# Four attention and expert layers on eight cores: the instruction order from one graph of steps, PSUM banks given out by that order, queries turned by transposes

**Profile.** The page is one execution under the profiler, slowest core; times in us unless marked ns, Lnnn a source line. Parts: engine busy times, 40 slices in busy tenths (PEclk is TensorE's granted clock), DMA queues, the critical chain, the costliest instruction groups (busy, mean ns, idle before and its releaser), DMA issues.

```text
span 364.6 us, 8723 instructions; the slowest of 8 cores (356.0 to 364.6 us)
## 1 busy us (share of the span) xinstructions
PE 309.5 (85%) x3337; PEld 230.3 (63%) x3364; DVE 226.3 (62%) x690; ACT 181.0 (50%) x364; POOL 73.3 (20%) x159
## 2 busy tenths in 40 slices
PE   6898849997798979998999979988998777779794
PEld 3334529874597829976796729756786354444494
DVE  5979756366956474586778464855995763352322
ACT  2465628783177523474327524564246373246273
POOL 9801025010351015010301015010401000010110
PEclk9699969999699969999999967999999999795799
DMA  7990001200068001200065000210085000000000
GB/s 195 313 268 18 2 3 58 68 8 2 1 207 288 2 2 48 72 14 2 2 175 174 2 2 29 64 42 2 0 256 210 2 3 2 0 0 2 2 1 7
DMA packets 11238, 23.18 MB, mean 64 GB/s; under 512 B 1773, under 2 KB 6718, under 8 KB 11070
## 3 DMA queue, kind: packets, MB, share of 16 engines
q1 hardware_dynamic: 10910, 22.50, 19.9%
q10 hardware_dynamic: 288, 0.13, 0.1%
HBM read 21.32 MB, written 1.25 MB: 62 GB/s over the span
## 4 chain that ended last, share of the span: by engine, by line
PE 62%; DVE 17%; issue 10%; ACT 8%; POOL 2%; another core or an unknown queue 0%; POOLq 0%; DVEq 0%; ACTq 0%
PE PS L1606 14%; PE PS L1620 9%; PE PS L722 8%; PE PS L697 6%; DVE NM L859 5%; PE PS L648 4%; ACT PT L809 4%; PE PS L627 3%; PE PS L349 2%; PE PS L1149 2%; PE PS L692 2%; DVE SEEN L856 2%; PE PS L738 1%; DVE XN L335 1%; PE PS L353 1%
## 5 line engine op out<-in xcount | busy, mean ns | idle before, releaser
L809 ACT ACTIVATE PT<-PS 128x1024 f32<-128x1024 f32 (+1 forms) x64 | 60.7, 979 | 20.2 <-PE PS L697 17.4
L1620 PE MATMUL PS<-W,H 128*128 128x128 f32 (+1 forms) x352 | 59.9, 279 | 0.5 <-DVE X L1488 0.3
L859 DVE TENSOR_REDUCE NM<-PS 128x1 f32<-128x512 f32 x80 | 52.5, 685 | 6.9 <-remote 5.0
L1606 PE MATMUL PS<-XNT,W 128*128 128x128 f32 (+1 forms) x384 | 53.3, 280 | 0.6 <-ACT XNT L1530 0.5
L648 PE MATMUL PS<-KOPS,QOP 128*128 128x512 bf16 x104 | 40.8, 399 | 13.2 <-DVE NM L859 5.9
L1620 PEld LDWEIGHTS PS<-W,H 128*128 128x128 f32 (+1 forms) x352 | 50.4, 193 | 2.2 <-ACT H L1539 0.4
L1606 PEld LDWEIGHTS PS<-XNT,W 128*128 128x128 f32 (+1 forms) x384 | 48.6, 191 | 2.0 <-issue 1.5
L1539 ACT ACTIVATE H<-PS,C 128x128 f32<-128x128 f32 x96 | 34.5, 367 | 13.0 <-PE PS L1606 5.9
L331 POOL TENSOR_TENSOR RSTD<-VE,MINUS_HALF 128x1 f32<-128x1 f32 x20 | 11.0, 565 | 134.7 <-DVE VE L326 134.7
L697 PE MATMUL PS<-QOP,KOPS 128*128 128x128 bf16 (+3 forms) x512 | 36.1, 217 | 1.6 <-ACT PT L809 1.1
L697 PEld LDWEIGHTS PS<-QOP,KOPS 128*128 128x128 bf16 x512 | 30.6, 98 | 9.1 <-DVE QOP L865 1.8
(11 more groups left out here) (222 smaller groups left out, 460.0 us busy)
## 6 DMA issues: line engine op xcount, KB each, us to landing
W<-in_we SPq DMA_DIRECT2D x16, 512.0 KB, 7.7
W<-in_we SPq DMA_DIRECT2D x8, 544.0 KB, 4.5
W<-in_we SPq DMA_DIRECT2D x8, 384.0 KB, 3.8
k_parts<-KPARTS SPq DMA_DIRECT2D x9, 128.0 KB, 1.7
KOPS<-k_parts SPq DMA_DIRECT2D x6, 192.0 KB
WA<-in_wattn SPq DMA_DIRECT2D x1, 1024.0 KB
KOPS<-k_parts SPq DMA_DIRECT2D x6, 128.0 KB
R<-in_rows SPq DMA_DIRECT2D x1, 648.0 KB
```

Of the source, the lines that this page charges most:

```text
L809: act.activation(filled(PT[:, u % 8, :]), filled(PS[u % 2 * 2][:, :]), ACT.Exp, scale=SCALE)\
L859: dve.tensor_reduce(m, x, AX.X, ALU.max).then_inc(*s["maxed"].plus(1))
L1606: ins = pe.matmul(bank(UPS[u % 3])[0:z, o:o + P], W[:, e, w:w + z], x, start=True, stop=True)
L1620: pe.matmul(bank(4 + r % 2)[:, 0:P], H[0:z, u % 4, j, :], W[0:z, e, down0 + c * P:down0 + (c + 1) * P], start=(c == 0), stop=(c == nch - 1 ...
```

**Old kernel.**

| what | value |
|---|---|
| time, median of 3 runs | 366.62 us |
| the profiled execution's own time | 366.37 us |
| its span on the slowest core | 364.6 us |
| spans of the 8 cores | 356.0 to 364.6 us |
| PE busy | 309.5 us (85%) |
| DVE busy | 226.3 us (62%) |
| ACT busy | 181.0 us (50%) |
| POOL busy | 73.3 us (20%) |
| chain that ended last | PE 62%, DVE 17%, issue 10%, ACT 8% |

**Reference program.**

```python
x = x + L0_xattn(layernorm(x), ctx_1024, mask)            # 16 heads of 8 features, 512 keys
x = x + L0_ffn(layernorm(x))                              # 8 experts, hidden 512, top 2 of 8 gates, gelu
x = x + L1_xattn(ctx_1024, layernorm(x))                  # key j seen if j // 4 <= i
x = x + L1_ffn(layernorm(x))                              # 8 experts, 352, gelu(x w1) * (x v1)
x = x + L2_xattn(layernorm(x), ctx_1024, masks)           # two masks
x = x + L2_ffn(layernorm(x))                              # 8 experts, 256, silu(x wg) * (x wu), sparsemixer gates
x = x + L3_xattn(layernorm(x), ctx_1024, ctx_1024)        # no mask
x = x + L3_ffn(layernorm(x))                              # conv of width 3, attention over its own 256 rows,
                                                          # then 8 experts, 512, relu, all experts by softmax
# each attention, for one head
scores = q @ k.T / sqrt(8)
attn = softmax(masked(scores))
out = (attn @ v)                                          # heads joined, then @ Wo.T
```

**Change tried.** The phases become one graph of steps for the whole kernel, and one list scheduler orders all five engines' queues from it: at each turn it takes the step that can begin first by the written durations, and among those the one with the longest way to the end. PSUM has eight banks with no fixed purpose: a step that needs one gets, when it is ordered, the free bank that was emptied longest ago, and TensorE waits for the step that emptied it. Scores can be three ahead of the maxima rather than two.

The queries are projected with the query on the partition, cut there into the repeated blocks of one bf16 tile HQ, and brought into the operand's rows by 4 bf16 transposes per 8 heads; the maxima go into the same tile and a second pass of transposes brings their rows, 8 heads at a time (before: 4 heads at a time, in 8 narrower transposes per 4 heads split by head parity, with two engines copying). A query bias is added by a second matmul on rows of ones. The keys of the first attention go by DMA through DRAM like those of the other three, where they were placed by matmuls. The keys of the last attention are transposed like the queries. The matmuls without use that stood behind the projections are gone; 24 short ones stand at the start. The experts' weights have ten slots instead of eight. The sums' results are copied, turned and divided 8 heads at a time rather than 4.

```diff
-LEADS = [8, 8, 8]
...
-WARM = [0, 2, 2, 2, 2, 2, 0, 2, 4]
...
+    def room(self, takes, bank_free, held):
+
+        when, found = 0.0, {}
+        for tenant, n in takes:
+            taken = [*held, *(b for mine in found.values() for b in mine)]
+            sets = [list(range(b, b + n)) for b in range(BANKS - n + 1) if not any(x in taken for x in range(b, b + n))]
+            if not sets:
+                return None, None
+            found[tenant] = min(sets, key=lambda mine: (max(bank_free[b] for b in mine), mine))
+            when = max([when] + [bank_free[b] for b in found[tenant]])
+        return when, found
+
...
+        free = dict.fromkeys(ON, 0.0)
+        begun, ended, known = {}, {}, {}
+        order = {e: [] for e in ON}
+        bank_free = [0.0] * BANKS
+        emptied_by = [None] * BANKS
+        held, places, emptied = {}, {}, {}
+        ready = [x for x in self.us if not left[x]]
+        while ready:
+            best = None
+            for step in ready:
+                e = ENGINE[step[0]]
+                begin = max([free[e]] + [ended[x] if x in self.behind[step] or e == "pe" and ENGINE[x[0]] == "pe" else known[x] for x in self.after[step]])
+                n = sum(k for _, k in self.takes[step])
+                if n:
+                    when = self.room(self.takes[step], bank_free, held)[0]
+                    if when is None:
+                        continue
+                    begin = max(begin, when)
+                want = way[step] + LEAD.get((step[0], *step[1:3]), LEAD.get(step[0], 0.0))
+                if best is None or (begin, -want) < best[:2]:
+                    best = begin, -want, step
+            assert best, ("no step can begin", ready)
+            begin, _, step = best
+            e = ENGINE[step[0]]
+            ready.remove(step)
+            for tenant, mine in self.room(self.takes[step], bank_free, held)[1].items():
+                for b in mine:
+                    held[b] = tenant
+                places[tenant] = mine
+                emptied[tenant] = [x for x in dict.fromkeys(emptied_by[b] for b in mine) if x and ENGINE[x[0]] != "pe"]
+            begun[step], ended[step] = begin, begin + self.us[step]
+            known[step] = ended[step] + self.lag[step]
+            free[e] = ended[step]
+            order[e].append(step)
+            if self.empties[step]:
+                for b in places[self.empties[step]]:
+                    del held[b]
+                    bank_free[b], emptied_by[b] = known[step], step
+            for y in then[step]:
+                left[y] -= 1
+                if not left[y]:
+                    ready.append(y)
...
+    add(("warm",), ("identity_b",), us=2.6, takes=[("warm",)], empties=("warm",), rank=60.0)
...
+        for h in range(HEADS):
+            i = ATTENTIONS.index((a, t)) * HEADS + h
+            two = [(*ATTENTIONS[(i - n) // HEADS], (i - n) % HEADS) for n in (1, 2, 3) if i >= n]
+            keys = [("own_k_copied_v" if h % 2 else "own_k_copied_a", h // 8)] if own else \
+                [("k_place", a, part) for part in range(3)] + ([("k_mask",)] if a == 0 else [("k_no_mask",)] if a == 2 else [])
+            add(("scores", a, t, h), ("placed_v" if h // 8 else "placed_a", a, t), *keys, ("scores", *two[0]) if two else None,
+                ("maxima", *two[2]) if len(two) > 2 else None, us=0.00043 * keys_in(a), takes=[("scores", a, t, h)])
+            masked = a == 2 or (a, t) == (1, 0)
+            add(("maxima", a, t, h), ("scores", a, t, h), ("maxima", a, t, h - 2) if masked and h >= 2 else None,
+                ("stairs",) if (a, t) == (1, 0) else ("unseen", t, 0) if a == 2 else None,
+                us=0.70 if masked else 0.6 if a < 4 else 0.34, empties=("scores", a, t, h), behind=[("maxima", *two[0])] if two else ())
+        for o in range(2):
...
-            def place(t, g):
-
-
-                if g:
-
-                    pe.wait_ge(*s["q_placed"].at(2 * t + 1))
-                else:
-
-                    pe.wait_ge(*s["q_rest"].at(t + 1))
-                if a == 0 and t == 0 and g == 0:
-                    pe.wait_ge(*s["place_q"].at(2))
-                for part, name in enumerate(("q_hi", "q_mid", "q_lo")):
-                    pe.wait_ge(*s[name].at(t + 1))
-                    for j in range(NP // 2):
-                        ins = pe.matmul(query_bank(a, t)[:, j * P:(j + 1) * P], PLACE_Q[:, NP // 2 * g + j, part, :],
-                                        QPARTS[:, part, t * P:(t + 1) * P], start=(part == 0 and j == 0),
-                                        stop=(part == 2), skip_group_check=True)
-                ins.then_inc(*s["q_set"].plus(1))
-
...
-            def scores(t, i):
-                c = HEADS * t + i
-                if i == 0:
-
-                    pe.wait_ge(*s["q_placed"].at(2 * t + 2))
-                if c >= 2:
-                    pe.wait_ge(*s["maxed"].at(c - 1))
-                if a == 0 and t == 0 and i % 2 == 0:
-                    pe.wait_ge(*s["k_copied"].at(i // 2 + 1))
-                    pe.wait_ge(*s["k_copied_v"].at(i // 2 + 1))
-                    if i == 0:
-
-                        pe.wait_ge(*s["k_zero"].at(2))
-                elif a and c == 0:
-
-                    pe.wait_ge(*ks["k_placed"].at(K_PLACED))
-                pe.matmul(bank(2 + i % 2), QOP[:, i // 2, t * P:(t + 1) * P], KOPS[:, a % 2, i, :],
-                          start=True, stop=True).then_inc(*s["scored"].plus(1))
-
...
-                for j in range(GROUP // 2):
-                    for m in range(2):
-                        ins = pe.transpose(bank(7).bitcast(BF16)[head_rows(m, SPECIAL), j * P:(j + 1) * P],
-                                           HL[:, t, GROUP // 2 * g + j, m, :], IDB[:, :], tile_position=(0, HALF * m))
-                ins.then_inc(*s["x_made"].plus(1))
...
-            def warm(t, i):
-
-
-                for _ in range(2):
-                    pe.matmul(bank(1), IDB[:, :], SPECIALS[:, :], start=True, stop=True)
...
-                    o = bank(K_BANKS[p % len(K_BANKS)])
-                    pe.matmul(o, PICK[:, :], MROW[:, :], start=True, stop=False, skip_group_check=True)
-                    for part in range(3):
-                        ins = pe.matmul(o, PLACE_K[:, p, part, :], KPARTS[:, part, :], start=False, stop=(part == 2),
-                                        skip_group_check=True)
-                    ins.then_inc(*s["k_set"].plus(1))
...
+            def high(a, t):
+                if a == 0 and t == 0:
+                    act.wait_ge(*done("ones", "queries"))
+                act.wait_ge(*done("project", a, t))
+                x, y = Q_HI
+                copy(HQ[:, t, :, DH * x:DH * y].rearrange("q h (b e) -> q h b e", e=DH),
+                     bank("project", a, t)[:, 0:P].rearrange("q (h e) -> q h e", e=DH).unsqueeze(2).to_broadcast([P, HEADS, y - x, DH]))\
+                    .then_inc(*ends("high"))
+
+            def shifted(a, t, o):
+                act.wait_ge(*done("shift_rows", a, t, o))
+                rows = slice(QUARTER, P)
+                copy(QOP[rows, 4 * o:4 * o + 4, tile(t)], bank("shift_rows", a, t, o, dt=BF16)[rows, 0:512].rearrange("p (j n) -> p j n", j=4))\
+                    .then_inc(*ends("shifted"))
+
...
+            def rest(a, t):
+                x = DH * Q_HI[0]
+                dve.wait_ge(*done("high", a, t))
+                tt(by_head(QREST[:, t, :]), by_head(bank("project", a, t)[:, 0:P]), HQ[:, t, :, x:x + DH], ALU.subtract)\
+                    .then_inc(*ends("rest"))
+
+            def mid(a, t):
+                x, y = Q_MID
+                dve.wait_ge(*done("rest", a, t))
+                dve.tensor_copy(HQ[:, t, :, DH * x:DH * y].rearrange("q h (b e) -> q h b e", e=DH),
+                                by_head(QREST[:, t, :]).unsqueeze(2).to_broadcast([P, HEADS, y - x, DH])).then_inc(*ends("mid"))
+
+            def low(a, t):
+                x, y = DH * Q_MID[0], DH * Q_LO[0]
+                dve.wait_ge(*done("mid", a, t))
+                tt(HQ[:, t, :, y:y + DH], by_head(QREST[:, t, :]), HQ[:, t, :, x:x + DH], ALU.subtract).then_inc(*ends("low"))
+
...
+            def room(*tenant):
+
+                for step in emptied[tenant]:
+                    pe.wait_ge(*done(*step))
+
+            def warm():
+                pe.wait_ge(*done("identity_b"))
+                room("warm")
+                for _ in range(24):
+                    pe.matmul(bank("warm")[:, 0:P], IDB[:, :], IDB[:, :], start=True, stop=True)
+
+            def keys(a):
...
+            def turn_rows(kind, a, t, g):
+                for j in range(4):
+                    ins = pe.transpose(bank(kind, a, t, g, dt=BF16)[:, tile(j)],
+                                       HQ[:, t, 8 * g + 2 * j:8 * g + 2 * j + 2, :].rearrange("q m c -> q (m c)"), IDB[:, :])
+                ins.then_inc(*ends(kind))
+
+            def query_rows(a, t, g):
```

(108 more changed lines are left out.)

2344 lines of the change are left out of this document (1028 added, 1316 removed).

**Estimate beforehand.** The prediction took TensorE to bound the kernel between its stage ends, and a chain through other engines the last part. It summed 8.3 + 4.2 + 3 + 2 - 2 = 15.5 us less, 351 us, range 338 to 367.

**Effect.** Run time went down by 5.3%.

The kernel after takes 347.11 us (median of 10 runs, 345.11 to 348.83) against 366.71 us: ratio 0.9473, 95% interval 0.9443 to 0.9502, 19.6 us less.

A forecast was written before the change was run, and what follows sets the result against it.

The forecast's parts named there:

- the prediction's own mechanism: Between the kernel's stage ends TensorE sets the time, so matmuls removed there shorten it nearly in full.
- a risk, of 26 us: Middle 240 us: scheduling by written durations doubles TensorE's 11% idle share, giving about 377 us; chance of slower 0.20.
- Matmuls taken away there count nearly in full: Between stage ends, where TensorE is the bound, removed matmuls save nearly their whole time, 0.065 us each.
- the placing of queries: Queries: 192 placing matmuls, 12.5 us, give way to full transposes costing 4.2 us, so 8.3 us less.
- the transposes of the maxima: Maxima: 128 narrow transposes become 64 full ones, 4.2 us less.
- two full stretches: From 60 to 100 and 140 to 180 us TensorE is busy 34.45 and 36.79 of 40 us.
- Dropping the matmuls without use costs 2 us: Matmuls without use, 8.9 us, stand in waits: dropping them saves nothing, and a longer low clock costs 2 us.
- The first attention's keys by DMA, 3 us less: First attention: key placing, 7.7 us of matmuls, becomes a DRAM store and load, beginning sooner but with latency; 3 us less.
- The last part, 2 us less: Last part: transposed keys there at once and scores no longer held between placings give perhaps 2 us.

**Why the prediction came out right in its sum, and which of its terms did not.**

The prediction had 351 us, 15.5 less than before, and a range of 338 to 367; the kernel took 347.11 us, 19.6 less. The range held, and that the sum came within 4 us is in part luck: two terms were mis-sized, one had the wrong sign, and two causes, the projections that left the middle and the order of the tiles, were not among the terms.

**The main cause: TensorE has less to do in the second and third layers, and its waits there did not grow.** Their two stages became 18.7 us shorter, where the median core gained 17.0 in all; the rest nearly cancels (the first layer 5.7 us longer, everything behind the third layer 4.1 us shorter). In them TensorE's busy time fell from 142.7 to 125.3 us and its idle time from 13.5 to 12.6 (means of eight cores). On the slowest cores, the key and value projections took 6.8 us there before and are done earlier now; matmuls on constants without use took 6.2 us and are gone; placing and narrow transposes took 11.3 us, and the transposes that replace them 5.9. This is an account from the two traces, and single changes agree with it: with three quarters of these projections left out the old kernel's two stages were 3.4 us shorter, with two thirds of the placing left out 5.8 us, and with 96 matmuls (6.2 us) added the new kernel's were 3.9 us longer. That TensorE's work sets the time there is the prediction's own mechanism, and it held. What it doesn't cover is that the matmuls without use had stood in waits: taken alone out of the old kernel they left TensorE idle for 17.2 us in these two stages instead of 13.5. The new kernel has no such matmuls and still only 12.6 us of waits. No run says which part of the new schedule closed them.

**The order of the tiles: no term of the prediction, and the new kernel has no gain without it.** The kernel before ran attention tile 0, its experts, attention tile 1, its experts; the kernel after runs both attention tiles and then both expert tiles. With the old order put back in the second and third layer alone, the new kernel took 356.91 us, 9.8 us more, with the same matmuls on TensorE. With it put back in all three layers one execution took 368.33 us, and the median core was 18 to 21 us slower. The prediction spoke of the order only as a risk, of 26 us. It read the dependencies as a new way to sort the same sequence, and missed that activations now wait for the last exponentials of the second tile. What the order does is seen in two places. With the old order everywhere TensorE waited 10.8 us for normalised rows ahead of an expert tile, with the new one 2.7: one tile's work covers the chain at the end of the other. And the same 3116 matmuls had a higher clock: in the run with two layers put back, TensorE's busy time was 5.0 us and its idle time 5.1 us more (means of eight cores).

This does not show that the old order cost the old kernel as much. The old kernel, with leads set by hand, waited only 4.7 us for those rows, and its TensorE idle time was 53.0 us in all against 67.4 in the new one. Nor is it why the second and third layers are shorter: with the old order everywhere they took 133.1 us in the new kernel (with a quarter of their attention work done before them), TensorE's idle time there was 12.0 us, and 7.0 us of the 8.4 us more of idle time came before the first layer ended (at 138.4 us against 117.5). That is where the keys come late. How much of the late start the new order hides, and what it would do for the old kernel, no run shows. Nor was it separated from the function table loads that go with it, 12 in the old order and 6 in the new.

**"Matmuls taken away there count nearly in full": in the middle mostly, over the whole kernel half.** The term was 8.3 us for the placing of queries and 4.2 us for the transposes of the maxima, 12.5 in all. Put back into the new kernel (14 us of matmuls) they cost 6.3 us: 3.9 of 6.2 us in the second and third layers, 2.1 of 2.1 in the fourth attention, but 0.3 of 4.2 up to the end of the first layer and nothing in the last part. With only a third of the placing left in the old kernel (8.3 us of matmuls less) about 4 us were gained; the second and third layers were 5.8 us shorter, and the first layer ended 3.8 us later. The price of one matmul, 0.065 us, was near (0.55 us for eight on the new kernel's chain). What failed is the step from two full stretches (89% busy) to all of the matmuls: two fifths of them stand in the first layer and the last part, where TensorE waits for something else. Nor is work in waits without value: with the 14 us added, the experts' first matmuls took 290 ns instead of 295.

**Dropping the matmuls without use costs 2 us: the sign was right, the size was 5 to 7.** Without them and with nothing else changed the old kernel's median core took 366.3 us, against 359.6 in the profiled execution of before and 361.1 over all of its executions on that chip. They run in waits, as predicted, and what they buy is the clock afterwards: the experts' first matmuls ("up") took 298 ns each instead of 280. The Trainium skill, "TensorE: Matmul & The Clock Gate", section "HAM oscillation — how this bites in real kernels", has it that idle gaps between bursts of matmuls make the next burst start at the half rate; the trace agrees, with a granted clock of 0.50 in the old kernel from 50 to 55 us, behind a stretch from 45 to 50 us in which TensorE was busy 1.29 us of 5. The new kernel pays this too: its cores had 0.894 to 0.908, those of before 0.918 to 0.956.

**The first attention's keys by DMA, 3 us less: wrong in sign at the start.** The first maxima began at 30.9 us instead of 20.9, and the first layer was done 5.7 us later. TensorE waited 12.0 us for the loads that place the keys. The prediction counted a store and a load through DRAM as one latency. It was eight loads that each held the issuing queue for 0.7 us and more, and that moved little at a time: in the kernel after the 16 DMA engines had a mean busy share of 0.20 from 16 to 20 us,

```profile
16.00:20.00 4.00, 1.89 (x16) 1.63 (x16) 1.75 (x7) 1.20 (x2) 0.00 (x0) 0.50 0.20 66
```

as much as three of the 16 working in full. The Trainium skill, "DMA: Bandwidth & Descriptors", section "Rules for kernel authors", says that the slowest dimension of the access pattern sets how many engines a DMA uses, and that a leading broadcast over c copies confines it to at most c of them; the loads of the high part have a leading broadcast of 3. The share of 0.20 agrees. No run here changed the layout of these loads, so this stays an explanation that was read, not tested. What was tested is the order on the queue: with all stores ahead of the loads the stores landed 2.7 us after their issue instead of 6.9 (core 0), and the first maxima came at 35.0 us, later still. No run put the placing by matmuls back, so what the late start costs the whole kernel is not measured.

**The last part, 2 us less: near, and not tested.** The last attention took 28.8 us instead of 31.3, but the last experts gave 1.5 of these 2.5 us back. The fourth attention, ahead of it, took 32.6 instead of 35.7.

Two smaller causes. The key and value projections of later attentions moved out of the middle to an earlier place: with three quarters of them removed, the old kernel was about 3 us faster, 3.4 in the two middle stages. The third score ahead and the freely given banks: with two banks for the scores the new kernel took 349.93 us, 2.8 more, of which 0.4 in the middle stages.

These prices don't add up to 19.6 us, and can't: each run was made on one of two kernels whose waits differ, and the same wait is filled by whichever work is left. That the order outweighs each of the others in the new kernel (18 to 21 us against 6.3 for the matmuls and 2.8 for the banks) is measured; that it is the same share of the way from the old kernel to the new one is not.

**What to carry to other kernels.**

When a kernel becomes one graph, look first at which dependencies changed, not only at which instructions went: an edge that moves the first activation behind the last exponential of another tile reorders everything, and taking it out again cost this kernel more than 14 us of added matmuls did. Price the work that leaves an engine stage by stage: where TensorE was 89% busy, more than half of what was taken or added came through, and in the stage that waited for its keys next to nothing. When putting one thing back undoes the whole gain, compare the stages too: here the added waits were in the first layer, and the gain is in the second and third. And matmuls that only fill waits have a value that shows in the mean duration of later matmuls of the same shape, so read that column before dropping them.

**What the runs showed of the hardware that was not expected.**

Matmuls on constants, 8.9 us of them, bought 5 to 7 us elsewhere through the clock (it is granted at 0.50 behind a wait, from 50 to 55 us of the old kernel, and at 1.00 in steady work, from 140 to 180 us, that is 1.2 and 2.4 GHz). With two 192 KB loads of 1 KB rows in flight and two stores behind them, the DMA engines were busy 0.20 of the time at 66 GB/s, and the eight loads that place the keys, issued in a row, held the issuing queue for 7.48 us. A store of 128 KB landed within 2 us of its issue with nothing ahead of it, and 7.2 us after its issue behind two such loads. Adding 14 us of matmuls to a kernel that is 80% busy raised its time by 6.3 us.
